# A graph transformer of four layers: norm, turn and columns of each pair of blocks done inside the loop, next keys beside the last pair, most queries behind the first scores

### What is the reference?

```python
def _layernorm(x, g, b):
    mu = jnp.mean(x, axis=-1, keepdims=True)
    var = jnp.mean(jnp.square(x - mu), axis=-1, keepdims=True)
    return (x - mu) * jax.lax.rsqrt(var + LN_EPS) * g + b
h = x @ Wn + bn                                  # [3125, 128]
for l in range(N_LAYERS):                        # 4
    Q = h @ WQ[l] + bQ[l]
    K = h @ WK[l] + bK[l]
    V = h @ WV[l] + bV[l]
    scores = jnp.sum(Q[dst] * K[src], axis=-1) * scale
    seg_max = jax.ops.segment_max(scores, dst, num_segments=n)
    e = jnp.exp(scores - seg_max[dst])
    seg_sum = jax.ops.segment_sum(e, dst, num_segments=n)
    attn = e / seg_sum[dst]
    messages = jax.ops.segment_sum(attn[:, None] * V[src], dst, num_segments=n)
    out = messages @ WO[l] + bO[l]
    h = _layernorm(h + out, ln_g[l], ln_b[l])
return h @ Wout + bout
```

### What was edited?

In the loop each step now also normalises the pair before it, turns it and writes its columns: variance by two instructions of DVE, Ln and Exp on ACT in place of the square root, four DVE instructions for the norm, two transposes on PE, one ACT activation. Columns of a layer are thus written in place while the layer runs. Around the last pair, PE makes keys of chunks 0 to 5 of the next layer (in the last layer output rows), then the first query chunk, then the last key chunk. The other six query chunks come behind the scores of block 0. The wide product of the weigh has 500 columns instead of 512. The rows of x for the last sum go to other memory.

```diff
-q, work = q_mem[:, 0:N], q_mem[0:T, :].rearrange("p (t d) -> p t d", d=D)
-parts = sbo("parts3", [T, NT, 6])
+q, late_x = q_mem[:, 0:N], q_mem[0:T, :].rearrange("p (t d) -> p t d", d=D)
+work = [sbo(f"pair_work{e}", [T, 2, D]) for e in range(2)]
+parts = [sbo(f"pair_parts{e}", [T, 2, 6]) for e in range(2)]
+eps = sbo("eps", [T, 1])
+moments = [sbo(f"pair_moments{e}", [T, 2, 2]) for e in range(2)]
...
-    stages += [(f"k{l}", NC, "dve"), (f"q{l}", NC, "act"), (f"v{l}", NC, "dve"), (f"normed{l}", NC, "act")]
+    stages += [(f"k{l}", NC - 1, "dve"), (f"q{l}", 1, "act"), (f"k_end{l}", 1, "dve"), (f"q_rest{l}", NC - 1, "act"), (f"v{l}", NC, "dve")]
...
-            banks.done(sp, f"q{l}", NC)
+            banks.done(sp, f"q_rest{l}", NC - 1)
...
-                sp.wait_ge(turned_ready, TURNED_AHEAD + LAYER_UNITS * LAYERS)
-                load_rows(sp, x[:, :, :].rearrange("p t d -> p (t d)"), G["x_dram"], x_in)
+                sp.wait_ge(q_staged, 2 * NT * LAYERS)
+                load_rows(sp, q_mem, G["x_dram"], x_in)
...
-                    banks.done(pool, f"q{l}", NC)
+                    banks.done(pool, f"q_rest{l}", NC - 1)
...
-        def project(l):
-            if l:
-                pe.wait_ge(loaded, ahead_loads(l - 1))
-            for name, weight in ((f"k{l}", w[:, 1, :]), (f"q{l}", w[:, 0, :])):
-                for c, (a, z) in enumerate(CHUNKS):
-                    if l:
-                        banks.done(pe, f"normed{l - 1}", c + 1)
-                    bank = banks.fill(pe, name, c)
-                    pe.matmul(bank[:, 0:z - a], weight, cols[:, a:z], start=True, stop=True).then_inc(banks.filled, 1)
+        def keys(l, c):
+            a, z = CHUNKS[c]
+            bank = banks.fill(pe, *key_bank(l, c))
+            pe.matmul(bank[:, 0:z - a], w[:, 1, :], cols[:, a:z], start=True, stop=True).then_inc(banks.filled, 1)
+        def queries(l, c):
+            a, z = CHUNKS[c]
+            bank = banks.fill(pe, *query_bank(l, c))
+            pe.matmul(bank[:, 0:z - a], w[:, 0, :], cols[:, a:z], start=True, stop=True).then_inc(banks.filled, 1)
+        def node_rows(c):
+            bank = banks.fill(pe, "node_out", c)
+            for j, t in enumerate(tiles_of(c)):
+                last = pe.matmul(bank[0:T, j * D:(j + 1) * D], cols[:, t * T:(t + 1) * T], w[:, 0, :], start=True, stop=True)
+            last.then_inc(banks.filled, 1)
+        def turn_rows(l, P, e):
+            pe.wait_ge(norm_made, P * 3 + (3 + 3 * PAIRS_OF * l))
+            for n in range(len(halves(P))):
+                last = pe.transpose(sum_ps[e][:, HALF + n * T:HALF + (n + 1) * T], work[e][:, n, :], ident[0:T, 0:T])
+            last.then_inc(rows_turned, 1)
+        def columns_made(l, pairs):
+            pe.wait_ge(out_read, SUMS_AHEAD + pairs + PAIRS_OF * l)
...
-                    terms = ((vals_high, wide), (vals_low, HALF))
+                    terms = ((vals_high, wide if single(P) else 4 * T), (vals_low, HALF))
...
+                    if u == OUT_AT + 6 and not single(P):
+                        turn_rows(l, P - 1, 1 - e)
...
-            first(scores)
+            for c in range(NC):
+                scores(0, 0, 1, c)
+            for c in range(1, NC):
+                queries(l, c)
+            for c in range(AHEAD):
+                scores(1, 1, 0, c)
             pe_rows(pe, banks, f"v{l}", [cols], [w[:, 2, :]])
             over_pairs(pe, step)
             for u in (UNITS - 2, UNITS - 1):
                 weigh(LAST_PAIR, 0, u)
+            columns_made(l, LAST_PAIR)
+            use = (lambda c: keys(l + 1, c)) if l < LAYERS - 1 else node_rows
+            use(0)
             out_rows(LAST_PAIR, 0)
-        def leave(l):
-            for c in range(NC):
-                ts = tiles_of(c)
-                for who in ("act", "dve"):
-                    pe.wait_ge(normed[who], owner[:ts[-1] + 1].count(who) + owner.count(who) * l)
-                bank = banks.fill(pe, f"normed{l}", c)
-                for j, t in enumerate(ts):
-                    end = pe.transpose(bank[:, j * T:(j + 1) * T], h[:, t, :], ident[0:T, 0:T])
-                end.then_inc(banks.filled, 1)
+            for c in range(1, NC - 2):
+                use(c)
+            turn_rows(l, LAST_PAIR, 0)
+            use(NC - 2)
+            if l < LAYERS - 1:
+                queries(l + 1, 0)
+            columns_made(l, PAIRS_OF)
+            use(NC - 1)
+        for c in range(NC - 1):
+            keys(0, c)
+        queries(0, 0)
+        keys(0, NC - 1)
...
+        def spread(l, P, e):
+            made = lambda n: P * 2 + (n + 2 * PAIRS_OF * l)
+            here = moments[e][:, 0:len(halves(P)), 1]
+            act.wait_ge(norm_made, P * 3 + (2 + 3 * PAIRS_OF * l))
+            act.sem_inc(G["passed"], 1)
+            act.activation(here, here, ACT.Ln, bias=eps[:, :]).then_inc(spread_made, 1)
+            act.wait_ge(spread_made, made(1))
+            act.sem_inc(G["passed"], 1)
+            act.activation(here, here, ACT.Exp, scale=-0.5).then_inc(spread_made, 1)
+        def columns(l, P, e):
+            act.wait_ge(rows_turned, P + (1 + PAIRS_OF * l))
+            act.sem_inc(G["passed"], 1)
+            act.activation(cols[:, columns_of(P)], sum_ps[e][:, HALF:HALF + width(P)], ACT.Identity, bias=affine[:, 1:2], scale=affine[:, 0:1]
+                           ).then_inc(out_read, 1)
...
+                    if u == OUT_AT + 3 and not single(P):
+                        spread(l, P - 1, 1 - e)
+                    if u == UNITS - 1 and not single(P):
+                        if isinstance(P, int) and P == 1:
+                            act.wait_ge(loaded, ahead_loads(l))
+                        columns(l, P - 1, 1 - e)
...
-            first(exponential, 0)
+            for c in range(NC):
+                if c + 1 < NC:
+                    queries(l, c + 1)
+                exponential(0, 0, 1, c)
...
+            if l < LAYERS - 1:
+                for c in range(3):
+                    keys(l + 1, c)
+            spread(l, LAST_PAIR, 0)
+            if l < LAYERS - 1:
+                for c in range(3, NC - 2):
+                    keys(l + 1, c)
+            columns(l, LAST_PAIR, 0)
+            if l < LAYERS - 1:
+                keys(l + 1, NC - 2)
+                act.wait_ge(scaled, l + 2)
+                queries(l + 1, 0)
+                keys(l + 1, NC - 1)
...
-                for half in halves(P):
-                    b = block_of(P, half)
-                    dve.wait_ge(residual_added, b + (1 + NT * l))
-                    dve.sem_inc(out_read if half else G["passed"], 1)
-                    made = dve.bn_stats(parts[:, bass.ds(b, 1), :].rearrange("p a d -> p (a d)"),
-                                        work[:, bass.ds(b, 1), :].rearrange("p a d -> p (a d)"))
-                return made
+                    dve.scalar_tensor_tensor(out=work[e][:, n:n + 1, :], in0=sum_ps[e][0:T, n * D:(n + 1) * D].unsqueeze(1), scalar=den[:, b],
+                                             in1=h[:, b, :], op0=ALU.mult, op1=ALU.add).then_inc(residual_added, 1)
+                for n, half in enumerate(halves(P)):
+                    dve.wait_ge(residual_added, block_of(P, half) + (1 + NT * l))
+                    dve.sem_inc(G["passed"], 1)
+                    last = dve.bn_stats(parts[e][:, n, :], work[e][:, n, :])
+                last.then_inc(norm_made, 1)
...
+            def variance(P, e):
+                dve.wait_ge(norm_made, P * 3 + (1 + 3 * PAIRS_OF * l))
+                dve.sem_inc(G["passed"], 1)
+                for n in range(len(halves(P))):
+                    last = dve.bn_aggr(moments[e][:, n, :], parts[e][:, n, :])
+                last.then_inc(norm_made, 1)
...
+            def normalise(P, e):
+                dve.wait_ge(spread_made, P * 2 + (2 + 2 * PAIRS_OF * l))
+                dve.sem_inc(G["passed"], 1)
+                scaled_by = lambda n: (moments[e][:, n, 0:1], moments[e][:, n, 1:2], ALU.subtract, ALU.mult)
+                for n, half in enumerate(halves(P)):
+                    dve.tensor_scalar(h[:, bass.ds(block_of(P, half), 1), :], work[e][:, n:n + 1, :], *scaled_by(n))
+                for n in range(len(halves(P))):
+                    last = dve.tensor_scalar(work[e][:, n, :], work[e][:, n, :], *scaled_by(n))
+                last.then_inc(norm_made, 1)
...
+                    if u == OUT_AT + 2 and not single(P):
+                        variance(P - 1, 1 - e)
+                    if u == OUT_AT + 4 and not single(P):
+                        normalise(P - 1, 1 - e)
...
-            chain(dve, post_marks, residual(LAST_PAIR, 0))
-        def leave(l):
-            norms[l].scales(dve, post_marks)
-            for t in range(NT):
-                if owner[t] == "dve":
-                    norms[l].tile_by_dve(dve, t).then_inc(normed["dve"], 1)
+            if l < LAYERS - 1:
+                scale_query_bias()
+                keys(l + 1, 0)
```

(90 more changed lines are left out.)

### Where does the old version spend its time?

How to read it: one execution, slowest core, us unless ns; L and a number is a source line. 1 busy time by engine, 2 the same in 40 slices (tenths; PEclk the granted TensorE clock), 3 DMA queues, 4 the chain that set the end, 5 groups by cost and what they waited for, 6 DMA issues and landing times. The chain is left out here.

```text
span 2925.6 us, 60022 instructions
## 1 busy us (share of the span) xinstructions
PE 2529.3 (86%) x19214; PEld 2078.1 (71%) x19214; DVE 2428.7 (83%) x5326; ACT 1999.4 (68%) x3999; POOL 203.9 (7%) x481
## 2 busy tenths in 40 slices
PE   3888878878488888788892999989999999989998
PEld 2555555557366666567662799979998899979997
DVE  9999999844699999899996788868887788878886
ACT  7666666621478888788873677767776777767775
POOL 1000000000000000000000111101110111111110
PEclk9999999988689998998886999999999999999999
DMA  2233233264133336333220434324332333323332
GB/s 53 101 130 115 94 137 116 114 262 155 47 111 111 111 111 177 130 111 111 104 74 9 162 136 149 132 73 156 131 134 110 115 142 143 110 106 142 131 142 78
DMA packets 86696, 349.26 MB, mean 119 GB/s; under 512 B 47273, under 2 KB 59361, under 8 KB 59616
## 3 DMA queue, kind: packets, MB, share of 16 engines
q1 hardware_dynamic: 86469, 346.34, 33.3%
HBM read 279.61 MB, written 65.67 MB: 118 GB/s over the span
## 5 line engine op out<-in xcount | busy, mean ns | idle before, releaser
L1916 ACT ACTIVATE awcol<-aturned 125x500 fp32r<-125x500 f32 (+2 forms) x652 | 373.4, 573 | 311.3 <-PE aturned L1823 308.0
L2013 DVE TENSOR_TENSOR awcol<-aturned,awcol 125x500 fp32r<-125x500 f32 (+2 forms) x652 | 427.9, 656 | 116.1 <-ACT awcol L1916 110.7
L1835 PE MATMUL asum<-awcol,vals_high 125*128 125x512 f32 (+1 forms) x1300 | 477.6, 388 | 0.0
L1404 PE MATMUL gturned<-ident,grow 125*125 125x125 f32 x2500 | 412.7, 307 | 3.8 <-ACT grow L1314 3.8
L1835 PE MATMUL asum<-awcol,vals_low 125*128 125x256 f32 x1300 | 402.8, 319 | 0.0
L1404 PEld LDWEIGHTS gturned<-ident,grow 125*125 125x125 f32 x2500 | 334.8, 205 | 83.1 <-issue 77.2
L1232 DVE SCALAR_TENSOR_TENSOR grow<-line,a_dst 125x3125 f32<-125x3125 f32 x100 | 347.6, 3476 | 18.7 <-PE gturned L1404 18.4
L1241 DVE CUSTOM_DVE_ANT_0 grow<-grow,bias 125x3125 f32<-125x3125 f32 x100 | 341.7, 3417 | 22.4 <-DMA bias<-bias_dram 7.4
L1314 ACT ACTIVATE grow<-grow,neg 125x3125 f32<-125x3125 f32 x100 | 290.4, 2904 | 88.2 <-DVE neg L1244 88.1
L1354 PE MATMUL gparts<-gwcol,h_mem 125*32 125x125 f32 x5000 | 247.9, 293 | 101.8 <-ACT gwcol L1327 101.8
L1327 ACT ACTIVATE gwcol<-gturned 125x1000 f32<-125x1000 f32 x300 | 282.1, 1002 | 19.3 <-PE gturned L1404 19.1
(11 more groups left out here) (309 smaller groups left out, 4897.7 us busy)
## 6 DMA issues: line engine op xcount, KB each, us to landing
abias<-bias_dram SPq DMA_DIRECT2D x100, 1562.5 KB, 6.5
bias<-bias_dram SPq DMA_DIRECT2D x50, 1562.5 KB, 6.6
bias_dram<-lnrow SPq DMA_DIRECT2D x25, 1562.5 KB, 5.2
counts_dram<-pair SPq DMA_DIRECT2D x13, 1562.5 KB, 6.5
pair<-counts_dram SPq DMA_DIRECT2D x13, 1562.5 KB, 16.0
line<-lines_dram SPq DMA_DIRECT2D x4, 1367.2 KB
fixed<-kp SPq DMA_DIRECT2D x250, 4.0 KB, 1.7
agg<-counts_dram SPq DMA_DIRECT2D x2, 1367.2 KB
```

The costliest lines, as they stand in the source:

```text
L1404: last = pe.transpose(bank[q % RING][:, j // 4, j % 4 * T:(j % 4 + 1) * T], row[n % RING][:, t * T:(t + 1) * T], ident[0:T, 0:T])
L1835: last = pe.matmul(sum_ps[e][:, 0:n_cols], left[:, t, :], buffer[:, j * wide:j * wide + n_cols], start=(t == 0 and n == 0), stop=(t == NT ...
L1916: act.activation(operand(P, e, u, 0), turned(P, e, u), ACT.Copy).then_inc(high_copied, 1)
L2013: dve.tensor_tensor(operand(P, e, u, 1), turned(P, e, u), operand(P, e, u, 0).bitcast(FP32), ALU.subtract).then_inc(low_made, 1)
```

### How long did it take before?

| what | us |
|---|---|
| median of 3 runs (2918.11 to 2926.19) | 2922.86 |
| the profiled execution's own time | 2927.33 |
| its span | 2925.6 |
| busy: PE, DVE, ACT, POOL | 2529.3, 2428.7, 1999.4, 203.9 |
| last weigh of the first layer starts (0.40 long) | 1932.64 |
| first scores of the second layer start | 1956.80 |
| last weigh of the last layer starts (0.40 long) | 2901.53 |
| 21 tiles normalised by DVE after a layer | 5.47 |
| one addition of output rows on DVE, four tiles | 0.69 |

### What was expected?

TensorE was taken to set the pace in the loop, with gains at the seams. Sum: 2922.9 + 3 (loop) - 13 (seams) + 4 (layer 0) - 8 (end) + 8 (clock), about 2917 us; predicted 2916, range 2896 to 2932.

### Faster or slower?

The edit cost 1.0% of the run time.

| | us |
|---|---|
| before, median of 4 runs | 2924.53 (2918.11 to 2931.24) |
| after, median of 4 runs | 2958.54 (2951.52 to 2961.78) |
| after over before | 1.0102, 95% interval 1.0083 to 1.0120 |
| profiled execution after: its own time, its span | 2951.52, 2949.7 |

The account below looks back on a forecast made before the run.

Parts of the forecast that it names:

- should be hidden: Loop over pairs: per pair about 1.4 us of added VectorE work, which has over 4 us spare, costs no time.
- three seams, late block 1 taken off: Between layers: each of three seams saves 4.3 us after the later block 1 is counted, 13 us in all.
- first layer: late block 1, less the earlier first scores: Layer 0: loses 4 us.
- half clock behind the new stall: If TensorE's new stall lowers the clock in some layers as the old wait did, some 8 us go back.
- the end: After the last weigh: first addition of output rows near 2908 instead of 2916.22, saving 8 us.
- The loop costs 3 us: Loop over pairs, whole kernel: TensorE gains 14 us of transposes and loses some 11 us through narrower products.
- The transposes: TensorE in the loop: 23 more a layer at 0.15 us each, 14 us in all.
- The narrower product: TensorE in the loop: 12 of 512 columns fewer in 1,200 matmuls, 388 against 397 ns, some 11 us saved.
- The seam: Between layers: 23.8 us from last weigh's end to first scores become about 11; block 1 follows at 13.6 instead of 5.1.
- slower outcome: Half clock after each layer's stall, and VectorE's norm delaying low parts a quarter microsecond a pair: about 2936 us; slower 0.21.

### Why was the prediction wrong?

The forecast was 2916 us, likely faster; measured were 2958.5, slower by 34.

**The main cause was not in it: VectorE fetching its loop again.** The prediction said that what VectorE takes on inside the loop "should be hidden", since it had over 4 us spare in each pair. That step failed. The busy time did stay hidden: in a stretch of the loop without the waits PE is busy 264.67 of 265 us. But the prediction weighed VectorE only by its busy time, and had no term for its code. The change put more instructions into VectorE's loop over pairs (248 to 262 in layers 1 to 3) and moved it. In the third layer the loop came to lie so that each return waits: 8.75, 8.35 and 8.27 us. TensorE waited 18.1 us for it in all, and ran some 4 us behind each wait at half clock (0.51 and 0.50 granted over the 4 us behind the second and the third). That layer took 347.7 us where its neighbours took 323.6.

With 40 empty instructions ahead of the loops the waits vanished and the third layer took 324.4 us. With 167 of them, which put the second layer's loop where the third one's had been, the second layer took 348.4 us and the third 324.0. And the old kernel, given nothing but 14 empty instructions in the loop and 17 ahead of it, took 2952.1 us with the same three waits. So it is shown that the place of the loop's code causes the loss, and not the work in it. It is 24 of the 34 us. Whether the greater length is needed too is not shown, as no loop of 248 instructions stood at that place.

That the waits are fetches is argued from the queue of instructions. Each kernel with the bad place moved 15 to 17 more packets on it than its like without it (114 against 97 and 99, 115 against 99, 112 against 97), and three of them fall into each of the three waits. The Trainium skill, "Runtime: NRT & Kernel Launch", section "Instruction fetch mechanics", states that most engines hold two blocks of 256 instructions, and that a taken branch to a target outside them stalls for a fetch. By that, a loop of 248 instructions never touches more than two blocks, and one of 262 touches three at only 5 of 256 places (an estimate from the figures of that section). The traces agree with it: loops of 248 instructions never waited here, nor did loops of 262 at eight other places. That the bad loop touches three such blocks would need the offset at which the kernel's own code is loaded, which no trace shows.

**The other terms, from the traces of before and after.** The stretches count from the last addition ahead of the transformer, at 1609.0 and 1605.3 us.

| term, us over the whole kernel | forecast | measured |
|---|---|---|
| VectorE's waits at the loop's returns | none | +24.0 |
| inside of the loop | +3 | +14.3 |
| three seams, late block 1 taken off | -13 | -13.8 |
| first layer: late block 1, less the earlier first scores | +4 | +5.3 |
| half clock behind the new stall | +8 | +7.1 |
| the end | -8 | -9.1 |
| sum | -6 | +27.8 |

The first line is the third layer from its first to its last output rows, 289.9 us, against 265.8 with the change and the 40 empty instructions. The second counts 3.5 to 3.9 us for each layer.

**"The loop costs 3 us" for the whole kernel: too small, by 11.** From the first output rows of the second layer to its last ones it took 262.4 us before (1995.2 to 2257.6) and 265.8 (2004.0 to 2269.8) with the change and the 40 empty instructions, 3.5 us a layer. The transposes were sized at 0.15 us each by another's rows, and the 92 of them took 0.20: 18 us instead of 14. The narrower product saved 5 ns each, not 9, so 6 us and not 11. And 0.8 us a layer went in the last pair to waiting for the norm's result, a term that the prediction put at nothing.

**The seam: right in kind and size.** Forecast were 11 us between the last weigh's end and the first scores; measured were 10.4 (10.8 from its start). Forecast was that block 1 would come 13.6 us after the first scores, with a stall of 4 us; measured were 13.45 and 4.34. Thus the three seams gained 13.4, 12.2 and 13.2 us and each layer behind one gave back 8.3 at block 1, which leaves 13.8 in all.

**The clock: 7 us where 8 were forecast, though in every layer and not in some.** TensorE waits 4.34 us, and the scores behind it run 0.62 instead of 0.39 us each, at a granted clock of 0.60 over 1963 to 1967 (half speed, 1.2 GHz, for most of it; 0.51 over the six microseconds behind the same wait with the 40 empty instructions). The first output rows of a layer came 38.4 us after its first scores before, and 48.1 to 49.0 with the change. Of these 10 us, 8.3 are the late start of block 1, and the other 1.4 to 2.3 us a layer are counted here as the clock's. The prediction's slower outcome, 2936 us, also had VectorE's norm hold up the low parts in every pair. No trace shows that: PE has 0.33 us without work in 265 us of the loop. That the kernel with the 40 empty instructions took 2936.3 us is thus no sign for that outcome.

**That the place of the queries ate the gain is shown.** With all queries put ahead of the first scores (and the 40 empty instructions) block 1 comes 5.1 us after the first scores, the first output rows 38.4 us after them, the layers take 316.1 us instead of 324.4, and the kernel 2899.0 us: 24 us less than before. With the order of the change, six query chunks lie on ScalarE between exponentials, which cannot start before the maximum; they held up GpSimd, and GpSimd the next scores.

**The end: right.** Forecast were 8 us; the additions of output rows started 5.6 us after the last weigh (2940.37 against 2934.75), and the last weigh to the end fell from 24.1 to 15.0 us.

**What stays open.** The traces show 28 of the 34 us that the medians differ by. The profiled executions of the changed kernel were the shortest of theirs (2951.52 against a median of 2958.54; with the 40 empty instructions 2934.37 against 2936.26), and the one of before, at 2927.33, was longer than its median of 2924.53. Where the median execution of the changed kernel spends some 6 us more, no trace shows. The last addition ahead of the transformer, which no run changed, starts between 1604.8 and 1609.0 us over the six traces.

### What carries over to other kernels?

Before instructions are added to a loop that runs a few times, count those of each engine: here a body of 248 instructions was free at the three places where it lay, and one of 262 cost 7.9 to 8.9 us at every return at one place of nine. Padding ahead of the loop is a cheap test. Here a wait named "issue" that came once per return of a loop, with more packets on the queue of instructions, was this and not work. And when work is moved behind the first use of its stage, follow who waits for its last piece: here some 13 us at each seam were gained, and 8 us were lost again one block later, with about 2 more at half clock. And price an added instruction by a row of its own kind: the transposes and the narrower product were off by 9 us together.

### What did the runs show of the hardware?

- In three kernels a return of VectorE's loop at one place of its code waited 7.9 to 8.9 us; three returns made 25.4, 24.5 and 26.5 us. In the kernel after the change, three packets of the instruction queue fell into each of the three waits.
- A loop of 262 instructions was free at the starts 19, 108, 146, 157, 163, 197, 229 and 235, modulo 256, and cost 24 to 25 us over three returns at 68. Loops of 248 were free at 23, 132 and 170.
- An empty semaphore increment on VectorE took about 0.10 us: 167 of them left its next instruction idle for 16.89 us, 40 of them for 4.77 and none for 0.69.
- After 4.3 to 6.3 us without work, TensorE ran its next products at half the granted clock for 3 to 4 us where no further gap came: 0.62 us instead of 0.39 for 500 columns. In the kernel before, where a gap of 0.41 us came 2 us later, the half clock lasted from 1939 to some 1947 us.
